# Expert rows scattered to six places behind their token instead of gathered six by six at the end

**Profiler page.** The page is one execution under the profiler, slowest core; times in us unless marked ns, Lnnn a source line. Parts: engine busy times, 40 slices in busy tenths (PEclk is TensorE's granted clock), DMA queues, the critical chain, the costliest instruction groups (busy, mean ns, idle before and its releaser), DMA issues.

```text
span 875.9 us, 17949 instructions
## 1 busy us (share of the span) xinstructions
PE 651.0 (74%) x4273; PEld 510.6 (58%) x4273; DVE 569.0 (65%) x1369; ACT 388.9 (44%) x815; POOL 430.6 (49%) x590
## 2 busy tenths in 40 slices
PE   3977977977977435689999988888887787784330
PEld 2545454565555313578888878888787684453120
DVE  2455645645735559687778777778775679954544
ACT  2345355355355229466656666566564552000000
POOL 3132432333333018666666555564664534777774
PEclk9978978977986855699999999999999999986865
DMA  7062262063064023289999999998999983333332
GB/s 252 7 113 76 73 106 40 29 130 57 0 139 78 16 65 108 88 266 280 283 292 287 290 279 281 279 279 279 280 261 234 233 240 103 102 111 114 108 113 79
DMA packets 91225, 141.19 MB, mean 161 GB/s; under 512 B 15320, under 2 KB 64184, under 8 KB 90688
## 3 DMA queue, kind: packets, MB, share of 16 engines
q1 hardware_dynamic: 55360, 85.30, 34.7%
q0 software_dynamic: 12800, 34.62, 15.8%
q10 hardware_dynamic: 23040, 20.98, 7.3%
HBM read 103.06 MB, written 25.20 MB: 146 GB/s over the span
## 4 chain that ended last, share of the span: by engine, by line
SPq 25%; issue 19%; PE 18%; POOL 17%; DMA 11%; DVE 5%; ACT 4%; POOLq 1%; ACTq 0%; DVEq 0%
POOL yg L1592 10%; SPq L374 9%; SPq L516 7%; DMA w2b<-w_t 4%; SPq L520 4%; SPq L524 4%; PE PS L592 3%; POOL xg L1570 3%; DMA xg<-h_rows,ti 3%; PE PS L409 2%; PE PS L607 2%; PE PS L608 2%; POOL hot_s L1556 2%; DMA k_stack<-k_hi 1%; POOL ti L1579 1%
## 5 line engine op out<-in xcount | busy, mean ns | idle before, releaser
L1570 POOL DMA_INDIRECT xg<-h_rows,ti x156 | 162.4, 1041 | 130.1 <-POOL ti L1579 104.1
L807 PE MATMUL PS<-xgT,w1b 128*88 128x128 f32 x1280 | 173.7, 280 | 33.0 <-DMA w1b<-w_t 29.9
L807 PEld LDWEIGHTS PS<-xgT,w1b 128*88 128x88 f32 x1280 | 147.4, 160 | 51.5 <-issue 42.7
L1047 ACT ACTIVATE w_hi<-w2b 88x512 fp32r<-88x512 f32 x160 | 100.9, 631 | 127.9 <-DMA w2b<-w_t 121.9
L1401 DVE TENSOR_TENSOR w_lo<-w2b,w_hi 88x512 fp32r<-88x512 f32 x160 | 110.4, 690 | 72.2 <-ACT w_hi L1047 70.3
L1592 POOL DMA_INDIRECT yg<-expert_rows,ki x96 | 94.7, 987 | 37.3 <-issue 24.4
L819 PE MATMUL PS<-w_hi,hx_hi 88*128 88x256 f32 x320 | 104.1, 325 | 0.1
L1533 POOL TENSOR_SCALAR_AFFINE_SELECT s<-s 128x512 f32<-128x512 f32 x64 | 48.6, 760 | 89.7 <-ACT s L979 89.6
L1276 DVE TENSOR_TENSOR s<-s 128x768 f32<-128x768 f32 x64 | 49.3, 773 | 66.3 <-POOL s L1533 64.7
L819 PE MATMUL PS<-w_hi,hx_lo 88*128 88x256 f32 x320 | 91.0, 284 | 0.0
L819 PE MATMUL PS<-w_lo,hx_hi 88*128 88x256 f32 x320 | 90.6, 283 | 0.0
(11 more groups left out here) (176 smaller groups left out, 1100.3 us busy)
## 6 DMA issues: line engine op xcount, KB each, us to landing
w1b<-w_t SPq DMA_DIRECT2D x160, 176.0 KB
w2b<-w_t SPq DMA_DIRECT2D x160, 176.0 KB
expert_rows<-yb ACTq DMA_DIRECT2D x160, 128.0 KB
k_stack<-k_hi SPq DMA_DIRECT2D x64, 64.0 KB, 2.4
mod_row<-modulation_rows SPq DMA_DIRECT2D x4, 1024.0 KB, 5.1
q_stack<-q_hi SPq DMA_DIRECT2D x56, 64.0 KB, 2.3
xg<-h_rows,ti POOLq DMA_INDIRECT x156
q_stack<-q_lo SPq DMA_DIRECT2D x32, 64.0 KB, 2.4
```

Source lines behind the costliest of these rows:

```text
L807: last = mm(PS[0:IP, 4 + b, i * P:(i + 1) * P], w1b[:, slot, c, i * IP:(i + 1) * IP], xgT[:, b, c, :], start=(c == 0), stop=(c == EC - 1))
L1047: a(w2_hi[:, slot, :, :], w2b[:, slot, :, :], ACT.Identity).then_inc(s_w2h, 1)
L1570: g.indirect_dma_start(out=xg[:, slot, :], out_offset=None, in_=h2_dram, in_offset=bass.IndirectOffsetOnAxis(ap=index, axis=0)).then_inc(s ...
```

**Old kernel.**

| what | us |
| --- | --- |
| median of three runs | 882.61 (881.21 to 883.47) |
| the profiled execution, its own time | 877.64 |
| span of its trace | 875.9 |
| busy in the span: TensorE, VectorE, ScalarE, GpSimd | 651.0, 569.0, 388.9, 430.6 |
| first gather of expert rows starts | 357.68 |
| last gather of expert rows starts | 717.43 |
| first product of the shared expert starts | 729.00 |
| first gather of choices starts | 732.41 |
| mean busy share of the DMA engines, 460 to 560 us and 740 to 850 us | 0.92 and 0.35 to 0.39 |

**Computes.**

```python
router_logits = x @ gate_w.T
probs = jax.nn.softmax(router_logits, axis=-1)
topk_w, topk_idx = jax.lax.top_k(probs, K)              # K = 6 of 64 experts
topk_w = topk_w / jnp.sum(topk_w, axis=-1, keepdims=True)
combine = jnp.sum(jax.nn.one_hot(topk_idx, E) * topk_w[..., None], axis=1)
h = _silu(jnp.einsum('th,eih->tei', x, experts_w1))     # inner width 176
y = jnp.einsum('tei,ehi->teh', h, experts_w2)
routed_out = jnp.einsum('teh,te->th', y, combine)
g, u = jnp.split(x @ shared_gate_up.T, 2, axis=-1)      # shared inner width 352
shared_out = _silu(g) * u @ shared_down.T
x = x + gb * (routed_out + shared_out)                  # gb: a gate row per batch
```

**Change tried.** Each tile's result is scattered by GpSimd, row by row, to row 6 x token + choice of a DRAM tensor of 12288 rows; slots that hold no token get an address beyond its end and are dropped by the bounds check. The six products that find the token of a slot are kept apart in six banks, so that the choice is known too. At the end SyncE reads each token tile back as one transfer, 6 KB to a partition. The loops of GpSimd are written out, so that no index column is copied. The rings of gathered rows and of weights have eight buffers, those of the parts and results stay at four. The 18 steps that make the choices' weights lie between the first expert tiles. The gate and the residual go from VectorE to GpSimd, and ScalarE's queue stores the output.

```diff
-RING = 4
+RING = 8
+PARTS = 4
...
-        y_dram = nc.dram_tensor("expert_rows", [SLOT_TILES * P, E], F32, kind="Internal").ap()
+        y_dram = nc.dram_tensor("choice_rows", [TOK * TOPK, E], F32, kind="Internal").ap()
...
+        dest_of = sb("dest_of", [P, SLOT_TILES], U32)
...
+            for part in range(PARTS):
+                sp.wait_ge(s_yd[part], 16 * (SLOT_TILES // PARTS))
+            for i in range(TILES):
+                if i >= TPG:
+                    sp.wait_ge(s_acc, i - TPG + 1)
+                sp.dma_start(yg[:, i % TPG, :, :].rearrange("p k f -> p (k f)"),
+                             y_dram[i * P * TOPK:(i + 1) * P * TOPK, :].rearrange("(p k) f -> p (k f)", k=TOPK))\
+                    .then_inc(s_yg[i % TPG], 16)
...
+                    last = mm(PS[:, 2 + k, 0:SLOT_TILES], hot_s[:, b, k, :], hot_g[:, b, k, :],
+                              start=first, stop=final)
...
+            pe.wait_ge(s_hit, 1)
...
-            def store(tile, slot):
-                act.wait_ge(s_yb, tile + 1)
-                act.dma_start(y_dram[bass.ds(tile * P, P), :], yb[:, slot, :]).then_inc(s_yd[slot], 16)
...
+            def store(i):
+                act.wait_ge(s_final, i + 1)
+                act.dma_start(out[i * P:(i + 1) * P, :], acc[:, i % TPG, :]).then_inc(s_out[i % TPG], 16)
...
-            v.tensor_copy(tok_of[:, :], PS[:, 3, 0:SLOT_TILES]).then_inc(s_tok, 1)
+            of_choice = PS[:, 2:2 + TOPK, 0:SLOT_TILES]
+            link(v.tensor_reduce(tok1, of_choice.rearrange("p k g -> p g k"), AX_X, ALU.add))
+            v.tensor_scalar(tok_of[:, :], tok1, -1.0, 0.0, ALU.add, ALU.max).then_inc(s_tok, 1)
+            v.scalar_tensor_tensor(out=hit, in0=of_choice, scalar=0.0,
+                                   in1=C("choice").unsqueeze(2).broadcast_to([P, TOPK, SLOT_TILES]),
+                                   op0=ALU.is_gt, op1=ALU.mult).then_inc(s_hit, 1)
+            v.tensor_scalar(no_row, tok1, 0.0, float(2 ** 20), ALU.is_equal, ALU.mult)
+            dve.wait_ge(s_hit, 1)
+            link(v.tensor_reduce(hit_sum, hit.rearrange("p k g -> p g k"), AX_X, ALU.add))
+            link(v.scalar_tensor_tensor(out=dest, in0=tok1, scalar=float(TOPK), in1=hit_sum,
+                                        op0=ALU.mult, op1=ALU.add))
+            v.tensor_tensor(dest_of[:, :], dest, no_row, ALU.add).then_inc(s_dest, 1)
...
+                else:
+                    weight((step - 5) // 3, (step - 5) % 3)
...
+            SHARES = 4 + 3 * TOPK
+            AHEAD = 3 * RING + 2
             copy_x(0, 0, first=True)
-            for g in range(RING + 2):
+            for g in range(AHEAD):
                 copy_x(g + 1, (g + 1) % RING, first=g == 0)
-                lows(g, g % RING, (g - 2, 0, g - 2, True) if g >= 2 else None)
-                if g >= 3:
+                lows(g, g % RING, (*two_before(g, 0), g < 2 + PARTS) if g >= 2 else None)
+                if 3 <= g < 2 + SHARES:
                     dve.wait_ge(s_share, g - 2)
-                if g >= 2:
+                if 2 <= g < 2 + SHARES:
                     share(g - 1)
...
+            def combine(i):
+                t = i % TPG
                 dve.wait_ge(s_sp, i + 1)
-                dve.wait_ge(s_yg[t], 16 * TOPK * (j + 1))
-                if not first:
-                    dve.wait_ge(s_out[b], 16 * rnd)
+                dve.wait_ge(s_yg[t], 16 * (i // TPG + 1))
+                if i >= TPG:
+                    dve.wait_ge(s_out[t], 16 * (i // TPG))
                 for k in range(TOPK):
-                    src = PS[:, 4 + t, 0:E] if k == 0 else acc[:, b, :]
-                    ins = v.scalar_tensor_tensor(out=acc[:, b, :], in0=yg[:, t, k, :],
-                                                 scalar=wk[:, k, bass.ds(i, 1)], in1=src,
+                    src = PS[:, 4 + t, 0:E] if k == 0 else acc[:, t, :]
+                    ins = v.scalar_tensor_tensor(out=acc[:, t, :], in0=yg[:, t, k, :], scalar=wk[:, k, i:i + 1], in1=src,
                                                  op0=ALU.mult, op1=ALU.add)
                     if k < TOPK - 1:
-                        chain(ins)
+                        link(ins)
                 ins.then_inc(s_acc, 1)
...
+            def scatter(tile):
+                pool.wait_ge(s_yb, tile + 1)
+                g.indirect_dma_start(out=y_dram, out_offset=bass.IndirectOffsetOnAxis(ap=dest_of[:, tile:tile + 1], axis=0),
+                                     in_=yb[:, tile % PARTS, :], in_offset=None, bounds_check=TOK * TOPK - 1,
+                                     oob_is_err=False).then_inc(s_yd[tile % PARTS], 16)
+
+            for tile in range(RING):
+                gather(tok_of[:, tile:tile + 1], tile)
+            pool.wait_ge(s_dest, 1)
+            for tile in range(SLOT_TILES):
+                scatter(tile)
+                if tile + RING < SLOT_TILES:
+                    pool.wait_ge(s_xt, tile + 1)
+                    gather(tok_of[:, tile + RING:tile + RING + 1], tile % RING)
+
+
+            pool.wait_ge(s_ws, 16 * 4)
+            for i in range(TILES):
+                pool.wait_ge(s_acc, i + 1)
+                g.tensor_tensor(acc[:, i % TPG, :], acc[:, i % TPG, :], gate_row[:, i // 2, :], ALU.mult).then_inc(s_gate2, 1)
+                pool.wait_ge(s_gate2, i + 1)
+                g.tensor_tensor(acc[:, i % TPG, :], acc[:, i % TPG, :], x_all[:, i * E:(i + 1) * E], ALU.add)\
+                    .then_inc(s_final, 1)
```

More of the change, by code:

```diff
@@ L63 @@
 for _name, _n in (("ident", P), ("centre", P), ("centre_swap", P), ("var", P), ("cos", N), ("sin", N),
-                  ("one", 1), ("eps", 1), ("token", TILES), ("steps", TOK // P)):
+                  ("one", 1), ("eps", 1), ("token", TILES), ("steps", TOK // P), ("choice", TOPK)):
     CST[_name] = (_at, _at + _n)
@@ L208, in build @@
         sact = late("sact", [P, len(SH_CHUNKS), GROUP])
-        ti = late("ti", [P, RING], U32)
+        hit = yg[:, 2, :, 0:SLOT_TILES]
+        tok1, hit_sum, no_row, dest = (yg[:, 3, k, 0:SLOT_TILES] for k in range(4))
         xg = late("xg", [P, RING, E])
@@ L214, in build @@
         hx = late("hx", [IP, 2, IC, P])
[L215 to L221, removed]
+        hx_hi = late("hx_hi", [IP, PARTS, IC, P], F32R)
+        hx_lo = late("hx_lo", [IP, PARTS, IC, P], F32R)
+        w2_hi = late("w2_hi", [IP, PARTS, IC, E], F32R)
+        w2_lo = late("w2_lo", [IP, PARTS, IC, E], F32R)
+        yb = late("yb", [P, PARTS, E])
+        acc = late("acc", [P, TPG, E])
         gate_row = late("gate_row", [P, B, E])
@@ L333, in build @@
         s_w2 = [sem(f"w2_loaded{i}") for i in range(RING)]
-        s_yd = [sem(f"rows_stored{i}") for i in range(RING)]
+        s_yd = [sem(f"rows_stored{i}") for i in range(PARTS)]
         s_xt = sem("rows_turned")
@@ L343, in build @@
         s_yb = sem("outer_copied")
[L344 removed]
         s_slots = sem("slots_ready")
[L346 to L347 removed]
+        s_yg = [sem(f"choices_loaded{i}") for i in range(TPG)]
         s_share = sem("choice_shares")
         s_acc = sem("choices_summed")
+        s_gate2 = sem("choices_gated")
         s_final = sem("rows_final")
[L351 removed]
+        s_out = [sem(f"out_stored{i}") for i in range(TPG)]
         s_wait = sem("waited")
@@ L780, in collect @@
                 for k in range(TOPK):
-                    last = mm(PS[:, 3, 0:SLOT_TILES], hot_s[:, b, k, :], hot_g[:, b, k, :],
-                              start=(first and k == 0), stop=(final and k == TOPK - 1))
+                    last = mm(PS[:, 2 + k, 0:SLOT_TILES], hot_s[:, b, k, :], hot_g[:, b, k, :],
+                              start=first, stop=final)
                 last.then_inc(s_hotm, 1)
+            pe.wait_ge(s_eo, 1)
             collect(0, 0, first=True)
@@ L815, in outer @@
                     pe.wait_ge(s_yb, tile - 1)
-                products = [(h[:, slot, i, :], w[:, slot, i, :]) for i in range(IC)
+                products = [(h[:, slot % PARTS, i, :], w[:, slot % PARTS, i, :]) for i in range(IC)
                             for h, w in ((hx_hi, w2_hi), (hx_lo, w2_hi), (hx_hi, w2_lo))]
@@ L832, in _ @@
             inner(1, 0, 1)
-            step(2, 0, 2, first=True)
-            step(3, 0, 3, first=True)
+            for r in range(2, RING):
+                step(r, 0, r, first=r < 4)
             LOOPS = SLOT_TILES // RING - 1
@@ L841, in _ @@
                 step(g + r, LOOPS, r)
-            inner(g + 3, LOOPS, 3)
-            for t in (g + 1, g + 2, g + 3):
+            inner(SLOT_TILES - 1, LOOPS, RING - 1)
+            for t in range(SLOT_TILES - 3, SLOT_TILES):
                 outer(t, t % RING)
-            pe.wait_ge(s_ws, 16 * 3)
+            pe.wait_ge(s_ws, 16 * 4)
             pe.wait_ge(s_h2k, TURNS)
@@ L1064, in _, with shared @@
                     highs(RING * q + r, q, r)
[L1065 to L1083, removed]
+            def shared(n):
+                i = n % 3
+                cn_ = SH_CHUNKS[i][1]
+                act.wait_ge(s_gp, n + 1)
```

(113 more changed lines are left out.)

34 lines of the change are left out of this document (13 added, 21 removed).

**Predicted.** The prediction took GpSimd's issuing to bound the expert stage, and TensorE and VectorE to pace the changed tail. A tail gain of 65 us against a stage loss of about 70 gave 888 us, between 858 and 925.

**After the run.** Slower: a run takes 1.9% more time than it did.

The changed kernel takes 899.79 us (median of four runs, 899.30 to 902.67), the kernel before on the same chip 883.04 us (four runs, 881.21 to 884.25): ratio 1.0189, 95% interval 1.0165 to 1.0213. It is slower by 17 us. On another chip the unchanged copy of it took 902.03 us (894.59 to 906.62) beside 890.66 us for the kernel before (884.96 to 893.81), ratio 1.0148 (1.0091 to 1.0206).

A forecast was written before the change was run, and what follows sets the result against it.

The forecast's parts named there:

- What bounds the stage before and after: Expert stage: GpSimd's issuing sets the pace, 2.13 us a tile before, 2.66 with a gather and a scatter each tile.
- a scatter with a bounds check: Expert stage, on GpSimd: cost shown by no row, taken as 1.03 + 0.30 us like a gather; the time turns on it.
- The length of the stage: Expert stage: to end near 799 us instead of 728, a loss of about 70.
- the 8 us of the weight steps: Expert stage: 18 weight steps between tiles make VectorE need 3.1 us a tile against 2.66, about 8 us more.
- the eight tiles behind it: End of the expert stage: eight tiles at 2.1 us follow the last gather, so the experts end near 791 us.
- 357 + 10 + 404 us: Expert stage: start at 357, eight gathers first in 10 us, 152 pairs in 404; last gather issued near 774 us.
- The tail: After the experts: without 96 gathers, paced by TensorE and VectorE, some 82 us in place of 147, a gain of 65.
- 74.5 us of shared work: Tail, on TensorE: 42.7 + 31.8 us of shared work, beside VectorE's six multiply-adds of 488 ns for each of 16 tiles.
- The start: Start of the expert stage: about 357 us, the same as in the kernel before.
- The net: Whole kernel: 65 us gained in the tail and 70 lost in the expert stage nearly cancel.
- 0.38 for a faster kernel: Whole kernel: chance of faster 0.38, beside 0.07 for no change and 0.55 for slower.
- a pair of 2.45 us with stalls absorbed: Expert stage, strongest way to faster: constant addresses and waits give 2.45 us a pair, deep rings absorb stalls; kernel 855 us.

**Why the prediction was right in direction and too small in size.**

**The main cause of the slowdown is the second indirect transfer for each tile on GpSimd.** The expert stage went from 371.3 to 445.7 us (442.4 in a second trace). With the scatter alone replaced by the old whole-tile store from ScalarE's queue, the stage took 365.0 us and the kernel 816.17 us in its one run, against 899.79 and 902.03 us with it; its tail read as many bytes, though not the rows of its choices. With every scatter issued and none of its rows written, the kernel took 897.28 us and the stage 441.6: the issue costs the time, the writes 1 to 4 us of it.

**What bounds the stage before and after: right.** The forecast said that a gather and a scatter of 1.03 + 0.30 us each would make 2.66 us a tile, above the 2.13 of the kernel before. Measured were 2.70 us, with 1.05 us for each instruction and gaps of 0.30 us. The unknown on which it said that the time turns, a scatter with a bounds check, proved as costly as a gather: 1.02 us undisturbed against 0.97.

**The length of the stage: right to 1 to 4 us, in part by luck.** It was forecast from 357 to 799 us, a length of 441 from the first gather; 445.7 and 442.4 were measured. The terms inside fit less well. Added up as written, 357 + 10 + 404 us give 771 for the last gather and not 774, so the forecast's own terms make some 439 where it said 441. The last gather was to start some 417 to 425 us after the first, without and with the 8 us of the weight steps; it started 435.9 and 432.7 us after it, and the eight tiles behind it took 9.7 us where 17 were allowed. The two errors cancel. The 8 us for the weight steps put between the tiles were near in size: with the steps moved behind the experts the 33rd gather started 10.2 and 6.3 us sooner, and the stage was 6 and 2 us shorter. The reason was wrong in part. The forecast took VectorE, at 3.1 us a tile, for the limit there; but from 380 to 440 us VectorE was busy for 51.8 of 60 us, and GpSimd was full, because its instructions themselves grew from 1.05 to 1.41 us.

**The tail: the step that failed.** The forecast put it at some 82 us in place of 147, a gain of 65. The tail measured 87.2 us, a gain of 60. The forecast counted 74.5 us of shared work for TensorE, which leaves 7.5 us behind it. TensorE's phase ran from 811.2 to 884.1 us, 72.9 us. That this met the 74.5 is luck: the products took only 65 us (the down products 404 ns each where they had taken 508, at a granted clock of 0.92 over the tail in place of 0.77), and 8 us of waits for the last gated product of each group, which the forecast had at nothing, filled the gap. The 7.5 us behind it did not hold. Each group's four tiles are summed by VectorE after TensorE has made them, 3.5 us a tile; for three groups that passes beside the next group's products, and in the last one nearly three tiles are left when TensorE ends, with GpSimd's two steps and the store behind them: 14.3 us. VectorE's additions also took 552 ns on average in place of 488, and that is GpSimd's new work: the 62 additions of the tail beside which GpSimd stood idle took 485 ns each, the 18 beside which it multiplied or added took 785. What stands behind TensorE's last product is the term of the sum that was mis-sized, 14.3 us in place of 7.5, and the tail with it by 5.

**The start: missed.** The stage was taken to start at 357 us as before. The first gather started at 365.5 and 363.0 us in the two traces. Most of that was already there at the end of attention: the last reciprocal of attention, whose code is untouched, starts at 290.1 us in the trace of before and between 289.3 and 296.8 in six traces of the changed kernel and its variants with rings of eight. From there to the first gather it is 67.6 us before, 68.7 and 69.1 after. That 1 to 1.5 us fits the six banks that are now added before the token is known, one VectorE instruction of 1.16 us; no run tried it alone.

**The net.** Two large terms, 65 and 70, were subtracted to give 5 us. Errors of 5 us in the tail, 4 in the stage (1 in the second trace) and 1 at the start, all the same way, then made about 16 of the 17 measured. The forecast's own range held the time, but its 0.38 for a faster kernel leaned on a pair of 2.45 us with stalls absorbed, and the rows did not have that: a gather took 0.97 us in the old expert stage and 0.95 in the old tail, and with a gap of 0.30 behind each the two already make 2.52 without a single stretched instruction.

**The rings of eight: not judged in the forecast, and needed.** The scatter of a tile stands before the gather of a later one on the same engine, so each gather now waits for a result and not just for a transpose. With both rings, of gathered rows and of weights, back at four buffers, each tile's gather, transpose, product, copy and scatter became one chain, and the kernel took 1952.67 us. Its stage took 9.3 us a tile; TensorE was idle for most of it and its granted clock was 0.55, which is part of the 9.3.

**What to carry to other kernels.**

Count the instructions of an issuing engine for each tile, the fixed gap included, before work is moved to it: here 96 gathers out of a tail saved 60 us (8 to 10 of them by the weight steps, which left it too), and 160 scatters into a stage where that engine could start a gather only every 2.0 us and did so every 2.13 cost 71 to 74, though the DMA engines became less busy. When two transfers share an in-order engine, write down what each waits for: a load queued behind a store inherits the wait for the result, and its ring has to cover the distance from load to result. Here a result came three tiles behind its transpose, four buffers were far too few and eight were enough; depths between were not run. When a forecast is the difference of two terms of 70 us, give each term an error of its own and let the chances follow from that.

**What the runs showed of the hardware.**

An indirect transfer on GpSimd is stretched by a VectorE instruction with two SBUF operands that is already running when the transfer begins, and not by one that begins later. The timeline of the changed kernel, GpSimd:

```profile
392.96 1.11 POOL L1564 DMA_INDIRECT xg<-h_rows,tok_of  x1 [0.30 <-DVE yb L1395]
394.38 1.02 POOL L1569 DMA_INDIRECT choice_rows<-yb,dest_of  x1 [0.30 <-issue]
395.70 2.23 POOL L1564 DMA_INDIRECT xg<-h_rows,tok_of  x1 [0.30 <-DVE yb L1395]
398.24 2.47 POOL L1569 DMA_INDIRECT choice_rows<-yb,dest_of  x1 [0.30 <-issue]
```

and VectorE:

```profile
393.14 1.20 DVE L1420 TENSOR_REDUCE wk<-ex 128x16 f32<-128x1024 f32 x1
...
395.87 1.21 DVE L1416 TENSOR_TENSOR ex<-pos,slot 128x1024 f32<-128x1024 f32 x1
...
398.27 0.40 DVE L1431 TENSOR_TENSOR hx_lo<-hx,hx_hi 88x256 fp32r<-88x256 f32 x1
398.61 1.21 DVE L1418 TENSOR_TENSOR ex<-ex,comb 128x1024 f32<-128x1024 f32 x1
```

Beside the reduction at 393.14 (one operand) the gather and the scatter took 1.11 and 1.02 us. Beside the product of two SBUF tiles at 395.87 (1.21 us) the gather took 2.23, 1.26 more than its 0.97; over the 0.40 and 1.21 us at 398.27 and 398.61 the scatter took 2.47, 1.45 more.

What decides is the order. Such a VectorE instruction of 0.68 us (the low part of the weights) or 0.41 us (that of the inner product) runs beside most transfers of the steady stage, and most of them are not stretched. In the two traces of the changed kernel, from 440 us on, 68 gathers began while one had run for over 0.05 us and had at least 0.15 us to go; each of them ended 0.85 us after it, so that they took 1.00 to 1.47 us. Beside 136 gathers none was running and one began more than 0.05 us after the gather; none of these took over 0.98 us. For scatters it is 76, of 1.02 to 1.49 us, ending 0.86 to 0.90 us after it, against 118, none over 1.03. In the long case at 395.70 the 0.40 us instruction was running and the 1.21 us one followed on it without a break; the gather ended 0.85 us after the second. A reduction with one operand in SBUF that was running when a scatter began at 412.94 us did not stretch it: 1.02 us.

SBUF — State Buffer of the Trainium skill, section Who interferes with whom, states that a VectorE instruction with two SBUF inputs contends with a GpSimd instruction that reads SBUF; these rows agree, if the transfer's instruction reads its index column there, which no row shows. The same section reports a probe in which a tensor_tensor did not stall a transfer issued by GpSimd; for these indirect ones the rows show the contrary, and the measurement decides.

The contention goes the other way too: in the tail 62 VectorE additions of two SBUF operands took 485 ns each with GpSimd idle, and 18 beside its multiplications and additions took 785.

Dropping all rows of a scatter by its bounds check makes it no cheaper to issue: 1.05 us with 12288 rows written and 1.05 us with none.
